# Six attentions in a row: all projections of five of them as three float32r products, x in 11 slots, transposes on 64 rows

## The chip, the cores and the metric

One core of one Trainium2 chip runs the whole program. The metric is device time in microseconds (us). Before the change the median of three runs is 2460.05 us (2456.91 to 2465.18).

## The reference

Sixteen sequences of 256 tokens with 256 features pass through six attentions of 16 heads (16 features each), with residuals, layer norms and three feed-forward blocks between. Attentions 0, 1, 3 and 5 take keys and values from a second input (the context), attentions 2 and 4 from x itself. Cut to its core:

```python
x  = x + attn0(x, ctx, masks) @ Wo0.T + bo0;      x = norm0(x)          # q, k, v with biases
x  = ln(x + attn1(x, ctx) @ Wo1.T + bo1)                                # q, k, v with biases
x  = ln(x + tanh(x @ w1.T + b1) @ w2.T + b2)                            # 1024 hidden
x1 = ln(x + attn2(x, x, causal) * m);             # length found from energies of query 0
x2 = ln(x1 + attn3(x1, ctx * m1) * m1)            # length found in the same way
x  = ln(x2 + (relu(x2 @ fc1.T + b) * m @ fc2.T + b) * m)                # 256 hidden
q  = ln(x, g_sa, b_sa);  q = q + attn4(q, q) @ sa_wo.T;  q = ln(q, g_qca, b_qca)
k, v = ln(ctx, g_kca, b_kca), ln(ctx, g_vca, b_vca)
q  = q + attn5(q, k, v) @ ca_wo.T
out = q + relu(ln(q, g_out, b_out) @ ffn_w1.T + b1) @ ffn_w2.T + b2      # 1024 hidden
```

Each attention is softmax(Q K^T / 4) V for every head. All is float32.

## The kernel before

A **unit** is one sequence in one attention: n = 16 a + u, 96 units. Scores are computed twice: once with queries in rows (`nat`, eight head pairs), from which VectorE takes the row maxima; the negated maxima (`nmt`, transposed) are then written by GpSimd's DMAs into rows of `q_st`, and the scores with keys in rows (`st`) come out shifted. ScalarE takes their exponential into `pt`, and `pvg` multiplies it by the values and a column of ones. `pvout` copies the sums out, `otr` transposes them back to tokens in rows (there they are divided), `ott` turns them again, and `opr` is the output projection of attentions 0, 1, 4 and 5.

The projections are `pq`, `pk`, `pvv` (queries, keys, values). They read x and the context transposed: `xtr` and `ctr` transpose with a matmul against the identity. `both_rows` issues the two halves of a projection. In a **plain** projection each half is a float32 matmul on 128 rows for each of two blocks of 128 features; the profile shows every one of them as two records. In a **three-product** projection (`SPLIT_X`, attentions 2 and 4) x and weights are each held as a float32r part, rounded (`xT_hi`, `qkv_hi`), and the rest (`xT_lo`, `weights_lo`), and the products hi·hi, hi·lo and lo·hi are summed. These are matmuls on 64 rows, two side by side into two banks of PSUM, each half of the projection going over both banks, so a second half waits until the first is through. The low part is made by VectorE from PSUM and the rounded part (`xtl`, L1265), so the transposed tile's banks stay taken until it has run. The feed-forwards of attentions 1 and 5 are already computed so.

The order of work is a table, `STEPS`: for each attention, each step has a position relative to 8 n (eight positions are one unit), with own positions for VectorE (d), ScalarE (a), GpSimd (g) and for the second half of a projection (q). `plan` lays all units on one axis, and each engine executes its steps in the order of its positions; units overlap by some six units. `Order` assigns the eight PSUM banks in that order, always the longest unused. A kind that is listed in `WIDE` takes two neighbouring banks. `keeps` and `RELEASE` say which steps hold their banks until a later step gives them back. SyncE issues all DMAs except the shifts, also in one order. x of all 16 sequences stays in the SBUF tile `xn`.

## Time and profile before

| what | us |
|---|---|
| median of three runs | 2460.05 |
| profiled execution (first to last instruction) | 2468.1 |
| TensorE busy in it | 2353.1 |
| VectorE busy | 1891.6 |
| ScalarE busy | 1453.6 |
| GpSimd busy | 1100.0 |

The profiled execution is 0.33% above the median of the runs. TensorE's matmuls run overlapped, so the busy time of a group is not what it costs; the distance from one start to the next in the order of time is. Idle time of an engine that is not the bottleneck costs nothing.

### The profile page before, as it was taken

How to read it: one execution, taken by the hardware profiler on the slowest of the kernel's cores; microseconds unless marked ns; L12 is line 12 of the kernel's file. 1: busy time of each engine (PE TensorE's matmuls, PEld its weight loads, DVE VectorE, ACT ScalarE, POOL GpSimd, SP SyncE). 2: the span in 40 equal slices, each digit the busy share in tenths (PEclk: the TensorE clock that was granted, in tenths of full speed). 3: DMA queues.
4: the chain of work that ended last, by engine and by line, in shares of the span. 5: the costliest groups of instructions: out<-in, count | busy, mean ns of one | idle time of the engine just before them, and what ended most of it. 6: DMA issues, size and time to landing. Idle time of an engine off the chain costs nothing.

```text
span 2468.1 us, 74288 instructions
## 1 busy us (share of the span) xinstructions
PE 2353.1 (95%) x29536; PEld 1830.1 (74%) x29536; DVE 1891.6 (77%) x4532; ACT 1453.6 (59%) x2321; POOL 1100.0 (45%) x1606
## 2 busy tenths in 40 slices
PE   6999999999999999999999999998999999999997
PEld 5777776788888778788766666666666678888876
DVE  6999998767777766777788888876788776666662
ACT  2545455555555554555566777665666677666664
POOL 1333433434444443554456787864234443333220
PEclk8999999999999999999999999999999999999999
DMA  7544433211111111322233222223222221111120
GB/s 204 135 123 116 108 91 95 91 64 67 64 63 61 45 56 49 116 89 89 87 104 101 93 82 91 73 77 127 90 86 86 94 72 60 60 63 64 60 84 14
DMA packets 138423, 209.26 MB, mean 85 GB/s; under 512 B 43857, under 2 KB 52321, under 8 KB 138082
## 3 DMA queue, kind: packets, MB, share of 16 engines
q1 hardware_dynamic: 113506, 201.03, 24.9%
q0 software_dynamic: 24576, 3.49, 1.1%
q8 instruction: 238, 3.90, 0.7%
q14 instruction: 103, 0.84, 0.1%
HBM read 40.70 MB, written 4.19 MB: 18 GB/s over the span
## 4 chain that ended last, share of the span: by engine, by line
PE 82%; DVE 9%; DMA 3%; issue 3%; ACT 2%; POOL 2%; SPq 0%; DVEq 0%; ACTq 0%
PE ps L685 20%; PE ps L688 14%; PE ps L928 12%; PE ps L757 9%; PE ps L1027 8%; PE ps L739 7%; PE ps L675 4%; DVE mx L1384 3%; PE ps L747 2%; DMA q_st<-shifts_t 2%; PE ps L678 2%; PE ps L762 2%; POOL q_st L1511 1%; PE ps L857 1%; ACT pt L1112 1%
## 5 line engine op out<-in xcount | busy, mean ns | idle before, releaser
L1112 ACT ACTIVATE pt<-ps 128x1024 f32<-128x1024 f32 (+1 forms) x768 | 751.6, 990 | 353.1 <-PE ps L757 235.8
L1511 POOL DMA_DIRECT2D q_st<-shifts_t x768 | 457.0, 600 | 825.8 <-DVE shifts_t L1396 824.8
L1384 DVE TENSOR_REDUCE mx<-ps 128x4 f32<-128x1024 f32 x560 | 675.6, 1217 | 182.8 <-PE ps L739 170.9
L757 PE MATMUL ps<-q_st,k_st 64*128 64x256 f32 (+1 forms) x3072 | 360.7, 316 | 32.2 <-DMA q_st<-shifts_t 20.8
L928 PE MATMUL ps<-pt,vaug 128*32 128x256 f32 (+1 forms) x6144 | 366.3, 377 | 3.6 <-ACT vT L1101 1.3
L739 PE MATMUL ps<-k_st,q_st 64*128 64x256 f32 (+1 forms) x3072 | 333.5, 300 | 17.4 <-ACT pt L1112 4.5
L757 PEld LDWEIGHTS ps<-q_st,k_st 64*128 64x128 f32 x3072 | 234.0, 187 | 134.8 <-issue 68.4
L739 PEld LDWEIGHTS ps<-k_st,q_st 64*128 64x128 f32 x3072 | 235.9, 188 | 71.0 <-issue 40.4
L928 PEld LDWEIGHTS ps<-pt,vaug 128*32 128x32 f32 x6144 | 182.6, 110 | 123.7 <-issue 17.2
L1162 ACT ACTIVATE hT<-ps,cols 128x256 f32<-128x256 f32 x288 | 121.1, 474 | 181.2 <-PE ps L688 126.3
L1027 PE MATMUL ps<-down_hi,hT_r 64*128 64x256 f32 x2048 | 210.4, 284 | 7.0 <-DVE hT_r L1300 6.6
L1557 POOL TENSOR_TENSOR xn<-xn,tiles 128x512 f32<-128x512 f32 x128 | 164.9, 1288 | 91.3 <-DVE xn L1194 67.4
L1027 PEld LDWEIGHTS ps<-down_hi,hT_r 64*128 64x128 f32 x2048 | 173.3, 186 | 17.3 <-issue 8.5
L688 PE MATMUL ps<-xF_hi,up_hi 64*128 64x256 f32 x1024 | 163.2, 304 | 12.5 <-DVE xF_lo L1284 3.6
L1496 POOL TENSOR_SCALAR rstd<-mv 128x2 f32<-128x2 f32 x144 | 33.0, 229 | 316.4 <-DVE mv L1189 311.2
L1119 ACT ACTIVATE ote<-ps 128x512 f32<-128x512 f32 x192 | 115.0, 599 | 94.0 <-PE ps L928 94.0
L1558 POOL TENSOR_TENSOR xn<-xn,tiles 128x512 f32<-128x512 f32 x128 | 164.6, 1286 | 10.0
L688 PE MATMUL ps<-xF_lo,up_hi 64*128 64x256 f32 x1024 | 151.2, 278 | 0.0
L688 PE MATMUL ps<-xF_hi,weights_lo 64*128 64x256 f32 x1024 | 151.1, 278 | 0.0
L1027 PE MATMUL ps<-weights_lo,hT_r 64*128 64x256 f32 x1024 | 149.7, 279 | 0.0
L685 PE MATMUL ps<-weights,cT 128*128 128x256 f32 x512 | 138.4, 396 | 0.0
L688 PEld LDWEIGHTS ps<-xF_hi,up_hi 64*128 64x128 f32 x1024 | 103.3, 185 | 33.4 <-PE ps L688 17.8
(154 smaller groups left out, 4799.6 us busy)
## 6 DMA issues: line engine op xcount, KB each, us to landing
q_st<-qk SPq DMA_DIRECT2D x576, 128.0 KB
k_st<-qk SPq DMA_DIRECT2D x576, 128.0 KB, 2.1
q_st<-shifts_t POOLq DMA_DIRECT2D x768, 4.0 KB, 1.9
weights<-in_weights SPq DMA_DIRECT2D x19, 512.0 KB, 4.6
cT<-in_ctx_t SPq DMA_DIRECT2D x32, 256.0 KB, 2.9
cn<-in_ctx SPq DMA_DIRECT2D x32, 256.0 KB, 2.8
xT<-in_x_t SPq DMA_DIRECT2D x16, 256.0 KB, 3.1
xn<-in_x SPq DMA_DIRECT2D x16, 256.0 KB, 3.4
```

Of the source, the lines that this page charges most:

```text
L685: return nc.tensor.matmul(out[:, swap, :], lhs[swap], rhs[swap], start=start, stop=stop)
L688: last = nc.tensor.matmul(out[:, half, :], lhs[half][rows], rhs[half][rows], start=start and not swap, stop=stop and bool(swap))
L739: return nc.tensor.matmul(scores_of(e)[:, j, hf, 0:keys], lhs, rhs, start=hf == 0, stop=last)
L757: return nc.tensor.matmul(scores_of(e)[:, j, kh, 0:S - q0], lhs, rhs, start=kh == first, stop=last)
L928: last = nc.tensor.matmul(bank[32 * j:32 * j + 32, c * S + q0:(c + 1) * S], vaug[:, rot, kh, slot, :], pt[:, at_p, side, kh * S:(kh + 1) * ...
L1027: last = nc.tensor.matmul(out[:, th, :], hT_r[rows, c + at, th * P:(th + 1) * P], down[rows, ch, :], start=step == 0 and c == 0 and at == ...
L1112: nc.scalar.activation(pt[:, g % PT_SLOTS, :, 0:used], scores_of(e).rearrange("p j a b -> p j (a b)")[:, :, 0:used], ACT.Exp, scale=SCALE) ...
L1162: last = nc.scalar.activation(part[:, 2 * (i % 2) + c, :], bank[:, c, :], ACT.Tanh if a == 1 else ACT.Relu, bias=col("u" + str(a), 2 * i + c))
L1384: last = nc.vector.reduce_max(out, found, AX)
L1511: nc.gpsimd.dma_start(rows[:, b], shifts_t[32 * b:32 * b + 32, i, :]).then_inc(split_in[rot][i], 16)
L1557: link(nc.gpsimd.tensor_tensor(x, x, tile2("g" + name), ALU.mult))
L1558: nc.gpsimd.tensor_tensor(x, x, tile2("b" + name), ALU.add).then_inc(ln_done, 1)
```

## The change

- `pq`, `pk`, `pvv` of attentions 1, 3 and 5 and `opr` of 1, 4 and 5 become three-product projections. That is 12 kinds of 16 units, 192 projections, each with 24 matmuls on 64 rows in the place of 4 on 128 rows (8 records). Along TensorE's whole order, L685's 1248 matmuls become 480 and L688's 5376 become 9984.
- Their inputs get low parts: `xtl` now runs for attentions 1 to 5, and new are `ctl` (the context, attentions 1, 3 and 5) and `otl` (before `opr`). In attention 1 the context arrives transposed by DMA and ScalarE rounds it (`chi`). Weights of all these are split by VectorE ahead (`WSP`). In attention 5 the two gains of the context's norm go into the weights and its two biases into constants made once (`kvb`), so that one transposed context serves keys and values; the value's evacuation goes from ScalarE to VectorE there.
- `otr` of attentions 1 to 5 transposes on 64 rows: 160 steps with 8 matmuls of 64 columns for 4 of 128.
- x is kept in 11 slots. After each attention's last norm SyncE writes it to DRAM (`stx`, 80 times 256 KB) and reads it back for the next attention (`ldx`, 80 more).
- Banks are given in pairs that begin at an even number, and a step that needs one bank takes one whose partner is taken.
- All positions of `STEPS` are new.

```diff
-WIDE = {"nat": range(NA), "st": range(NA), "pq": (2, 4), "pk": (2, 4), "pvv": (2, 4),
+WIDE = {"nat": range(NA), "st": range(NA), "pq": range(1, NA), "pk": range(1, NA), "pvv": range(1, NA), "opr": (1, 4, 5),
         "ff1": (1, 5), "ff2": (1, 5), "ff2a": (1, 5),
-        "xtr": (1, 2, 3, 4, 5), "xff": (1, 3, 5), "ctr": (3, 5), "ott": (1, 4, 5), "pvt": (0,)}
+        "xtr": (1, 2, 3, 4, 5), "xff": (1, 3, 5), "ctr": (3, 5), "otr": range(1, NA), "ott": (1, 4, 5), "pvt": (0,)}
 SCALED_LN = (2, 3, 4)
 ALIGN = 32
-SPLIT_X = (2, 4)
+SPLIT_X = (1, 2, 3, 4, 5)
 SPLIT_H = (1, 5)
+SPLIT_O = (1, 4, 5)
+SELF = (2, 4)
+XW = 11
...
-    0: [("ldt", 0, -18.3636), ("pq", 0, -11.6913, {"q": -10.2153, "a": -10.4312}), ("pql", 0, -10.0394), ("pk", 0, -9.935,
...
+        0: [("ldt", 0, -18.1461), ("pq", 0, -12.9239, {"q": -12.7772, "a": -12.4925, "d": -82.5324}), ("pql", 0,
...
-WSP = {1: (-62, -54, -46, -38, 10, 12, 14, 16), 2: (-38, -30, -22), 4: (-32, -24, -16),
-       5: (-36, -32, -28, -24, -20, -16, -12, -8)}
+WSP = {1: (("d", 0, -62), ("d", 1, -54), ("d", 2, -46), ("d", 3, -38), ("q", 0, -34), ("k", 0, -30), ("v", 0, -26),
+           ("o", 0, -22), ("u", 0, 10), ("u", 1, 12), ("u", 2, 14), ("u", 3, 16)),
+       2: (("q", 0, -38), ("k", 0, -30), ("v", 0, -22)),
+       3: (("q", 0, -38), ("k", 0, -30), ("v", 0, -22)),
+       4: (("q", 0, -40), ("k", 0, -32), ("v", 0, -24), ("o", 0, 4)),
+       5: (("q", 0, -64), ("k", 0, -60), ("v", 0, -56), ("d", 0, -52), ("d", 1, -48), ("d", 2, -44), ("d", 3, -40),
+           ("u", 0, -36), ("u", 1, -32), ("u", 2, -28), ("u", 3, -24), ("o", 0, 16))}
...
+        add(8 * n - (12 if a == 0 else 20), "ldx", n, 0)
...
+RELEASE = {"pvout": "pvg", "len": "e0", "pql": "pq", "pkl": "pk", "xtl": "xtr", "xfl": "xff", "ctl": "ctr", "otl": "ott"}
+
+
+def no_release(e):
+
+    return e[0] == "xfl" and attention(e[1]) == 5 or e[0] == "ctl" and attention(e[1]) == 1
...
                 if wide(e):
-                    first = min((b for b in age if b + 1 in age), key=lambda b: (max(age[b], age[b + 1]), b))
+                    first = min((b for b in age if b % 2 == 0 and b + 1 in age), key=lambda b: (max(age[b], age[b + 1]), b))
                     banks = [first, first + 1]
                 else:
-                    banks = [min(age, key=age.get)]
+                    banks = [min(age, key=lambda b: (b ^ 1 in age, age[b]))]
...
-        return (kind in ("pvg", "e0", "pq", "pk") or kind == "xtr" and a in SPLIT_X
-                or kind == "xff" and a == 1)
+        return (kind in ("pvg", "e0", "pq", "pk", "xtr") or kind == "ott" and a in SPLIT_O
+                or kind == "ctr" or kind == "xff" and a == 1)
...
+        xn = sb("xn", [P, XW, 2, D])
...
+                        if n >= XW:
+                            sp.wait_ge(*x_out(n - XW))
+                            if attention(n - XW) in (1, 2):
+                                sp.wait_ge(msk_done, nth(("msk", n - XW, 0)))
+                        if a > 0:
+                            sp.wait_ge(*x_out(n - B))
+                        sp.dma_start(xn[:, n % XW], t["x"][u] if a == 0 else kept[u]).then_inc(x_loaded[n % XW], 16)
+                    elif kind == "stx":
+                        sp.wait_ge(ln_done, scaled(n, {1: 1, 3: 2}.get(a, 0)))
...
+                            x_hi, x_lo = (xT_hi[:, rot], xT_lo[:, rot]) if qk == 0 or a in SELF else (cT_hi[:, rot], cT_lo[:, rot])
                             for dk in range(2):
                                 w_hi, w_lo = ([part_w[:, dk, j * P:(j + 1) * P] for j in range(2)] for part_w in (hi, lo))
                                 both_rows(e, part, w_hi, [x_hi[:, dk, :]] * 2, dk == 0, False)
                                 both_rows(e, part, w_hi, [x_lo[:, dk, :]] * 2, False, False)
                                 last = both_rows(e, part, w_lo, [x_hi[:, dk, :]] * 2, False, dk == 1)
...
+                    elif kind == "kvb":
+
+                        pe.wait_ge(w_loaded[a], 16 * len(w_pieces(a)))
+                        pe.wait_ge(const_loaded, 64)
+                        bank = open_bank(e)
+                        wk, wv = w("k5", D), w("v5", D)
...
+                                nc.tensor.matmul(bank[:, j:j + 1], wk[:, dk, j * P:(j + 1) * P], col("bk", dk), start=dk == 0 and j == 0,
+                                                 stop=False)
+                        for dk in range(2):
+                            last = nc.tensor.matmul(bank[:, S:2 * S], col("bv", dk).to_broadcast([P, P]), wv[:, dk, :], start=False,
+                                                    stop=dk == 1)
+                        filled(e, last)
...
+                        if a in SPLIT_O:
+                            lo, hi = w("o" + str(a), D, weights_lo), upper_w("o" + str(a))
+                            for dk in range(2):
+                                s_hi, s_lo = ([part_x[:, dk, th * P:(th + 1) * P] for th in range(2)] for part_x in (ot_hi, ot_lo))
+                                both_rows(e, part, s_hi, [hi[:, dk, :]] * 2, dk == 0, False)
+                                both_rows(e, part, s_hi, [lo[:, dk, :]] * 2, False, False)
+                                last = both_rows(e, part, s_lo, [hi[:, dk, :]] * 2, False, dk == 1)
+                            filled(e, last, part)
+                            continue
...
+                            wait_out(act, ("kvb", n, 0))
+                        if a == 1 or a == 5 and kind == "pk":
                             for j in range(2):
                                 last = nc.scalar.activation(dst[:, j * S:(j + 1) * S], bank[:, j, :], ACT.Identity,
-                                                            bias=col(kind[1] + "1", j))
...
+                    elif kind == "chi":
+                        act.wait_ge(cT_loaded[rot], 16 * nth(("ldt", n, 0), lambda m, j: m % 2 == n % 2))
+                        if u >= 2:
+                            wait_filled(act, ("pk", n - 2, 0))
+                            wait_filled(act, ("pvv", n - 2, 0))
+                        nc.scalar.activation(cT_hi[:, rot], cT[:, rot], ACT.Copy).then_inc(c_rounded, 1)
                     elif kind == "cmk":
...
-                        if a == 3:
-                            last = nc.scalar.activation(blocks_of(cT[:, rot]), bank, ACT.Copy)
-                        else:
-
-                            for dst, g, b in ((cT[:, rot], "gk", "bk"), (vT[:, rot], "gv", "bv")):
-                                for dk in range(2):
-                                    last = nc.scalar.activation(blocks_of(dst[:, dk:dk + 1, :]), bank[:, 2 * dk:2 * dk + 2], ACT.Identity,
-                                                                scale=col(g, dk), bias=col(b, dk))
-                        out_of_bank(e, last)
+                        nc.scalar.activation(blocks_of(cT_hi[:, rot]), bank, ACT.Copy).then_inc(c_rounded, 1)
...
+                    elif kind == "ctl" and a == 1:
+                        dve.wait_ge(c_rounded, nth(("chi", n, 0)))
+                        nc.vector.tensor_tensor(cT_lo[:, rot], cT[:, rot], cT_hi[:, rot].bitcast(F32), ALU.subtract).then_inc(c_split, 1)
+                    elif kind == "ctl":
+
+                        e = ("ctr", n, 0)
+                        bank = read_bank(e)
+                        wait_filled(dve, ("pk", n - 2, 0))
+                        wait_filled(dve, ("pvv", n - 2, 0))
+                        dve.wait_ge(c_rounded, B + nth(e))
+                        out_of_bank(e, nc.vector.tensor_tensor(blocks_of(cT_lo[:, rot]), bank, blocks_of(cT_hi[:, rot]).bitcast(F32), ALU.subtract))
+                    elif kind == "otl":
+
+                        e = ("ott", n, 0)
+                        bank = read_bank(e)
+                        wait_filled(dve, ("opr", n - 1, 0))
+                        dve.wait_ge(o_rounded, nth(e, lambda m, j: attention(m) in SPLIT_O))
+                        out_of_bank(e, nc.vector.tensor_tensor(blocks_of(ot_lo[:]), bank, blocks_of(ot_hi[:]).bitcast(F32), ALU.subtract))
                     elif kind == "xfl" and a == 1:
 
...
+                            bank = bank.rearrange("p (f q) g (s w) -> p f g q s w", f=2, w=32)
+                            own = rec[:, i].rearrange("p f (g q s) -> p f g q s", q=2, g=2)
+                            link(nc.vector.reciprocal(own, bank[:, :, :, :, :, HD]))
+                        if scaled_out(e):
                             dve.wait_ge(msk_done, nth(("msk", n - B, 0)))
+                            link(nc.vector.tensor_tensor(rec[:, i], rec[:, i], tmask[:, u, a - 2, :].unsqueeze(2).to_broadcast([P, 2, H // 2]),
+                                                         ALU.mult))
 
```

The positions of `stx` are 54.9, 42.7, 49.9, 60.6 and 62.9 in attentions 0 to 4. `ldx` of unit n + 11, which takes the same slot, stands at 88 - 20 = 68 on the same scale.

TensorE in attention 3, before. `cT` is the context transposed, `xT` is x, `ote` the attention's sums; L685 is a plain projection, L675 a transpose on 128 rows, L678 one on 64, L739 and L757 are `nat` and `st`:

```order
L739 MATMUL ps<-k_st,q_st 128x256 x4
L685 MATMUL ps<-xT,weights 128x256 x2
L678 MATMUL ps<-ident,cn 128x64 x8
L757 MATMUL ps<-q_st,k_st 128x256 x4
L928 MATMUL ps<-pt,vaug 32x256 x16
L739 MATMUL ps<-k_st,q_st 128x256 x8
L757 MATMUL ps<-q_st,k_st 128x256 x4
L675 MATMUL ps<-ident,ote 128x128 x4
L685 MATMUL ps<-cT,weights 128x256 x4
L757 MATMUL ps<-q_st,k_st 128x256 x4
L678 MATMUL ps<-ident,xn 128x64 x8
```

The same attention after (L747 is a three-product projection, L800 and L818 are `nat` and `st`, L993 is `pvg`):

```order
L993 MATMUL ps<-pt,vaug 32x256 x8
L818 MATMUL ps<-q_st,k_st 128x256 x4
L747 MATMUL ps<-xT_hi,qkv_hi 128x256 x2
L747 MATMUL ps<-xT_lo,qkv_hi 128x256 x2
L747 MATMUL ps<-xT_hi,weights_lo_50 128x256 x2
L747 MATMUL ps<-xT_hi,qkv_hi 128x256 x2
L747 MATMUL ps<-xT_lo,qkv_hi 128x256 x2
L747 MATMUL ps<-xT_hi,weights_lo_50 128x256 x2
L800 MATMUL ps<-k_st,q_st 128x256 x4
L747 MATMUL ps<-cT_hi,qkv_hi 128x256 x2
L747 MATMUL ps<-cT_lo,qkv_hi 128x256 x2
L747 MATMUL ps<-cT_hi,weights_lo_50 128x256 x2
```

The halves of the projections of values and of queries are now in turn with each other and with `nat` and `st`; each is six rows of two matmuls where it was one row of two.

VectorE in attention 3, before. `mx` are the row maxima, `rec` and `on` the division after `otr`, `shifts` the step `nmt`:

```order
L1408 RECIPROCAL rec<-ps 128x16
L1425 SCALAR_TENSOR_TENSOR on<-ps,tmask,rec 128x128 x2
L1186 BN_STATS stats<-xn 128x6 x2
L1189 BN_AGGR mv<-stats 128x2 x2
L1384 TENSOR_REDUCE mx<-ps 128x2x2
L1263 TENSOR_TENSOR qk<-ps,qk 128x512
L1393 TENSOR_SCALAR shifts<-mx 128x2x8
L1394 SCALAR_TENSOR_TENSOR shifts<-mx,shifts 128x2x8
L1396 STREAM_TRANSPOSE shifts_t<-shifts 128x32
L1384 TENSOR_REDUCE mx<-ps 128x2x2
```

And after:

```order
L1498 TENSOR_REDUCE mx<-ps 128x2x2
L1583 SCALAR_TENSOR_TENSOR xn<-ps,tmask,xn 128x256 x2
L1269 BN_STATS stats<-xn 128x6 x2
L1272 BN_AGGR mv<-stats 128x2 x2
L1356 TENSOR_TENSOR xT_lo<-ps,xT_hi 128x512
L1498 TENSOR_REDUCE mx<-ps 128x2x2
L1367 TENSOR_TENSOR cT_lo<-ps,cT_hi 128x512
L1507 TENSOR_SCALAR shifts<-mx 128x2x8
L1508 SCALAR_TENSOR_TENSOR shifts<-mx,shifts 128x2x8
L1510 STREAM_TRANSPOSE shifts_t<-shifts 128x32
```

Two writes of a low part, `xT_lo` and `cT_lo`, now stand about the maxima and ahead of `nmt`; attention 3 had neither.

SyncE in attention 1, before (`qk` are the queries and keys that go to their stacks):

```order
L587 DMA cT<-in_ctx_t 128x512
L624 DMA q_st<-zeros 4x4x256
L628 DMA q_st<-qk 32x2x512 x3
L628 DMA k_st<-qk 32x2x512 x3
L624 DMA q_st<-zeros 4x4x256
L628 DMA q_st<-qk 32x2x512 x3
L628 DMA k_st<-qk 32x2x512 x3
```

And after. `kept` is the DRAM copy of x:

```order
L682 DMA q_st<-zeros 4x4x256
L686 DMA q_st<-qk 32x2x512 x3
L686 DMA k_st<-qk 32x2x512 x6
L665 DMA kept<-xn 128x512
L662 DMA xn<-kept 128x512
L682 DMA q_st<-zeros 4x4x256
L686 DMA q_st<-qk 32x2x512 x3
L636 DMA cT<-in_ctx_t 128x512
L682 DMA q_st<-zeros 4x4x256
L686 DMA q_st<-qk 32x2x512 x3
L686 DMA k_st<-qk 32x2x512 x6
```

The store and the reload of x stand between the DMAs that place queries and keys (`qk`); before, the same DMAs followed each other.

## Rows read from the trace of the kernel before

**Rows 1.** The page: busy time by engine, and the chain's shares.

```profile
PE 2353.1 (95%) x29536; PEld 1830.1 (74%) x29536; DVE 1891.6 (77%) x4532; ACT 1453.6 (59%) x2321; POOL 1100.0 (45%) x1606
...
PE 82%; DVE 9%; DMA 3%; issue 3%; ACT 2%; POOL 2%; SPq 0%; DVEq 0%; ACTq 0%
```

**Rows 2.** Windows, one per attention (us, engines' busy us (instructions), clock, DMA, GB/s).

```profile
46.00:418.00 372.00, 369.68 (x4396) 279.24 (x4396) 348.41 (x1157) 188.02 (x233) 144.95 (x203) 1.00 0.44 113
418.00:915.00 497.00, 482.84 (x6020) 391.18 (x6018) 363.17 (x772) 278.59 (x491) 217.10 (x276) 1.00 0.19 64
915.00:1270.00 355.00, 341.96 (x5852) 279.33 (x5851) 271.68 (x709) 188.94 (x299) 173.26 (x252) 1.00 0.26 87
1270.00:1625.00 355.00, 343.05 (x3397) 244.04 (x3395) 302.24 (x632) 250.55 (x391) 264.09 (x399) 1.00 0.26 89
1625.00:1955.00 330.00, 303.36 (x3631) 223.75 (x3627) 258.68 (x527) 210.85 (x293) 140.02 (x236) 0.96 0.28 94
1955.00:2400.00 445.00, 433.96 (x5434) 349.38 (x5432) 300.31 (x614) 301.18 (x546) 146.38 (x220) 1.00 0.20 68
```

**Rows 3.** TensorE in order of time: start us, us, line, operands, records.

```profile
703.67 0.40 PE L739 MATMUL ps<-k_st,q_st 64*128 64x256 f32 x4
703.91 0.38 PE L688 MATMUL ps<-xF_hi,up_hi 64*128 64x256 f32 x2
...
724.50 0.40 PE L739 MATMUL ps<-k_st,q_st 64*128 64x256 f32 x4
724.83 1.13 PE L685 MATMUL ps<-xT,weights 128*128 128x256 f32 x4
...
728.48 0.51 PE L757 MATMUL ps<-q_st,k_st 64*128 64x256 f32 x4
```

**Rows 4.** The same, attention 3: a lone half of a plain projection.

```profile
1380.57 0.40 PE L739 MATMUL ps<-k_st,q_st 64*128 64x256 f32 x4
1380.90 1.13 PE L685 MATMUL ps<-xT,weights 128*128 128x256 f32 x4
1381.96 0.47 PE L678 MATMUL ps<-ident,cn 64*128 64x64 f32 x8
```

**Rows 5.** The chain of waits, attention 4: start us, us, what.

```profile
1702.12 0.71 PE ps L688 x12
1702.83 0.23 PE ps L739 x4
1703.07 0.91 PE ps L688 x12
```

**Rows 6.** TensorE in order of time, attention 2: three products, halves adjacent.

```profile
1034.11 0.37 PE L688 MATMUL ps<-xT_hi,qkv_hi 64*128 64x256 f32 x2
...
1036.01 0.43 PE L739 MATMUL ps<-k_st,q_st 64*128 64x128 f32 x4
```

**Rows 7.** The same: a transpose on 128 rows, and one on 64.

```profile
713.15 0.66 PE L675 MATMUL ps<-ident,ote 128*128 128x128 f32 x4
713.74 0.39 PE L1027 MATMUL ps<-down_hi,hT_r 64*128 64x256 f32 x2
...
716.41 0.47 PE L678 MATMUL ps<-ident,xn 64*128 64x64 f32 x8
716.71 0.41 PE L678 MATMUL ps<-ident,on 64*128 64x64 f32 x8
```

**Rows 8.** Groups by line: the write of a low part.

```profile
L1273 DVE TENSOR_TENSOR xT_lo<-ps,xT_hi 128x512 fp32r<-128x512 f32 x32 | 22.1, 692 | 22.4 <-ACT xT_hi L1141 22.1
```

**Rows 9.** Waits of TensorE in attention 4: us, times, longest.

```profile
PE ps L757 <- DMA q_st<-shifts_t: 14.7, 13, 3.9
```

**Rows 10.** The window where attention 5's weights arrive.

```profile
1680.00:1700.00 20.00, 15.68 (x185) 10.85 (x182) 12.68 (x32) 10.08 (x14) 9.87 (x18) 0.83 0.57 189
```

**Rows 11.** DMA by kind and by issue (count, KB, us to landing).

```profile
DMA packets 138423, 209.26 MB, mean 85 GB/s; under 512 B 43857, under 2 KB 52321, under 8 KB 138082
...
xn<-in_x SPq DMA_DIRECT2D x16, 256.0 KB, 3.4
```

315 lines of the change are left out of this document (172 added, 143 removed), and 119 rows, old and new, of tables (STEPS, USERS).

## Prediction

> **What bounds the kernel now.** I read the page first. TensorE is busy for 95% of the span and holds 82% of the chain that ends last; VectorE follows at 77% and holds 9% [rows 1]. Then the windows, cut at the first exponential of each attention [rows 2]. The reader is to see two things. TensorE is full in attention 0 (369.7 of 372 us) and nearly so in 1, 2, 3 and 5, and only attention 4 has a hole of 26.6 us (330 - 303.4) with a clock of 0.96. And VectorE is close behind in attention 0 (348.4 of 372, or 94%) and in attention 3 (302.2 of 355, 85%). So what a change takes from TensorE counts in full, except where VectorE is next. Last I read TensorE's order of time, where the distance between starts is the price of a step [rows 3 to 7]. The profiled execution took 2468.1 us, 0.33% above the median of 2460.05; I sum against the first and scale at the end.
>
> **Price of a projection.** Plain, halves adjacent: from 724.83 to 728.48 stand two projections, 3.65 us, so 1.83 each [rows 3]. Going into one costs more than going into a three-product one: the `nat` ahead of it takes 0.33 us (724.50 to 724.83) against 0.24 (703.67 to 703.91) [rows 3]. So 1.92. A lone plain half takes 1.06 us (1380.90 to 1381.96), after a `nat` of 0.33 [rows 4]: 1.15 with its entry, and 2.30 for a projection with its halves apart. Along the order of before, 104 of the 192 projections have adjacent halves and 88 have them apart: 104 x 1.92 + 88 x 2.30 = 402 us. Halves that stand beside another plain projection share an entry and an exit, which I put at 0.2 us for some 80 of them, leaving 386 us.
>
> Three products, halves apart by one `nat`: 0.71 + 0.91 = 1.62 us [rows 5]. Adjacent, the second half waits for the first to leave the two banks: 1034.11 to 1036.01, 1.90 us, so nothing is won on 1.83 to 1.92 [rows 6]. What the change wins thus hangs on the order, and the new one puts work between the halves of 155 of the 192, and of all 34 that were adjacent in attentions 2 and 4; 37 stay adjacent, 31 of them in attention 5. 155 x 1.62 + 37 x 1.90 = 321 us. The gain is 65 us, and 34 x 0.28 = 10 us on the old ones.
>
> **Transposes.** One `otr` on 128 rows takes 0.59 us (713.15 to 713.74), one transpose on 64 rows 0.30 (716.41 to 716.71) [rows 7]. That is 0.29, and 0.38 with the entry of 0.09; I take 0.33 for each of 160, or 53 us (46 to 61).
>
> **By attention**, projections and transposes together: attention 1 gains 64 x 2.01 - (61 x 1.62 + 3 x 1.90) = 24, and 32 x 0.33 = 11 for its transposes, 35 us. Attention 2: 9 + 11 = 20. Attention 3: 18 + 11 = 29. Attention 4: 6 + 11 = 17. Attention 5: 64 x 2.01 - (33 x 1.62 + 31 x 1.90) = 16, and 11, 27. In all 128 us of TensorE.
>
> Part of it is a matter of modes: along the order, changes between work on 64 rows and on 128 rows or 32 columns fall from 1182 to 701. The `nat` before a plain half costs 0.09 us more than one before three products [rows 3], which for 481 changes would be 43 us, already inside the prices above. The Trainium skill (TensorEngine Tiling, Key Properties) says that changing the tiling mode drains the engine; by that rule the 43 us are real wherever the steps stand, and if the dearer `nat` comes from something else, the sum loses up to 43 us.
>
> **Where VectorE takes it back.** A low part is one write of 0.692 us [rows 8]. Added are 48 for x, 48 for the context, 48 for the sums, 100 us in all, and 16 evacuations of values in attention 5. In attention 3, 14 `xtl` and 14 `ctl` fall between the first `nat` of that attention and the next: 302.2 + 28 x 0.692 = 321.6 us. VectorE reached 93.7% of attention 0 [rows 2], the highest of any window; at this share attention 3 takes 343 us, not the 326 that TensorE would allow. I take 343, a gain of 12 in the place of 29. It could be 0, if its present 85% is what the waits between the engines leave it (321.6 / 0.85 = 378 would even be slower by 23), or 29. In attention 1 VectorE goes to 363.2 + 14 x 3 x 0.692 = 392 us of 462, or 85%; in attention 4 to 258.7 and some 20 of low parts and weight splits, of 313, or 89%; in attention 5 it stays under 80%. There TensorE covers it. Attention 0 has no change of its own on TensorE, but four weight splits (two passes each, by the nearest row 0.692 a pass) and four first low parts, 8 us on an engine that is at 94% beside a TensorE at 99%: I charge 5 (0 to 8).
>
> **What lies beside other work.** ScalarE has 301 of 445 us in attention 5 at most (68%) [rows 2]; 16 `chi` are new and attention 5 loses three of its four copies per unit of the context, so it is not dearer. GpSimd has its steps in nearly the old order. `kvb` is six matmuls once. The DRAM copy of x adds 160 DMAs of 256 KB, 42 MB to 209, each some 3.4 us to landing [rows 11]; a store stands 10 or more positions behind its norm, a reload seven behind the store of the slot's last user, in units of 2.6 to 4 us a position, so neither should hold SyncE. If it did, the queries and keys behind it in that queue would be late, then `nat`. Even pairs of banks cost nothing by themselves, since most steps now take pairs. At the end of the last unit `otl` adds 0.7 us to a chain with nothing beside it, and the start as much: 2 us.
>
> **Sum.** 35 + 20 + 12 + 17 + 27 = 111, less 5, less 2: 104 us. 2468.1 - 104 = 2364, and times 2460.05 / 2468.1 that is 2356 us.
>
> **Rivals.**
> *Evacuation becomes the bound.* Waits for VectorE and ScalarE show in more than attention 3, since both get more to write and TensorE comes sooner. For it speaks attention 4, whose hole is there although VectorE is at 78% only, and where 14.7 us are waits for the shifts, that is, for the chain maxima, `nmt`, DMA [rows 2, 9]. Against it speaks attention 0, where both engines are full. Half of 35 + 20 + 17 + 27 is 50, nothing in attention 3, less 7: 43 us, 2417 us. Beside it: the Trainium skill (TensorEngine Tiling, PSUM Bottleneck) says that tiling speeds up TensorE but not the evacuation of PSUM, which may become the bottleneck; attention 3 is where rows 2 say so too.
> *The new positions also close the hole.* Attention 3 gives all 29, the 26.6 us of attention 4 go, and its clock, 0.96 with idle stretches between [rows 2, 10], comes back to 1.00 for some 5 more: 104 + 17 + 27 + 5 = 153, 2308 us.
> *The DRAM copy delays the shifts.* When attention 5's weights arrive, the DMA share is 0.57, TensorE is busy for 15.7 of 20 us and the clock is 0.83 [rows 10]. If x's two transfers do a quarter of this to each of the 80 units of attentions 1 to 5, 1.2 us each, 96 of the 104 us are gone: 2452 us, the same as before. Against it: a unit moves 2.2 MB now and 0.5 more then, and attention 0 runs full with a DMA share of 0.44 [rows 2].
> *TensorE waits for the low parts, and the change is slower.* The pair of banks of a transposed tile stays taken until VectorE has written the low part, and the projection behind needs that part. A write is 0.69 us, and the wait of VectorE for ScalarE's rounding was 22.4 us in 32, 0.70 each [rows 8]. If TensorE stands through both at 144 new low parts, that is 200 us: 2468 - 104 + 200 = 2564, scaled 2556. It turns the sign from 0.72 us per low part on. Against it: attentions 2 and 4 already work so, and attention 2 has TensorE at 96% [rows 2].
>
> **Chances.** Forecast 0.53, with a range of its own of 2332 to 2382 (the bounds of the transposes, of attention 3 and of 0). Evacuation 0.20. Hole closed 0.13. DRAM copy 0.06. Slower 0.08. For eight times in ten I take 2315 to 2422, which leaves out the last rival and part of the third and second. About 0.3% can be told from no change: faster 0.53 + 0.20 + 0.13 = 0.86, same 0.06, slower 0.08.
>
> **What would show each step.** In the profile after: L747 in twelves at 0.71 to 0.8 us where halves are apart; L737 at 0.3 us for eight; attention 1's window near 462 us, attention 2's near 335, attention 3's near 343 with VectorE at 93% or more and TensorE waiting for it, attention 4's near 313, attention 5's shorter by 27; VectorE's busy time near 2010 us. No wait of TensorE for `xn<-kept`. Wrong it is if the lone halves of three products cost 0.9 us or more, if a window other than attention 3's keeps its length, or if idle time of TensorE grows past 115 us in all.

## The result and the profile after

The changed kernel takes 2444.39 us (median of 5 runs, 2437.78 to 2447.74), beside 2460.05 of the kernel before in the same rounds: a ratio of 0.9925, with an interval of 0.9904 to 0.9947. (The two medians by themselves give 0.9936, within that interval.) It is faster, by 16 us, or less than 1%. 104 us had been forecast.

The page after, the lines that answer to [rows 1]: busy time by engine, and the shares of the chain that ended last (SPq is SyncE's queue, issuing or waiting to issue).

```profile
PE 2241.8 (92%) x33260; PEld 1833.0 (75%) x33260; DVE 2033.2 (83%) x4704; ACT 1442.4 (59%) x2291; POOL 1107.8 (45%) x1606
...
PE 69%; DVE 12%; SPq 5%; ACT 4%; DMA 4%; issue 4%; POOL 1%; DVEq 0%; ACTq 0%; POOLq 0%
```

TensorE's busy time fell by 111 us (2353.1 to 2241.8). The span fell by 24 (2468.1 to 2443.7). So TensorE now stands idle for 202 us in the place of 115, and SyncE, which had 0% of the chain, has 5%. TensorE gave most of what was asked of it (128 us by the forecast's distances), and other things took it back.

The windows after, cut at the first exponential of each attention. The first is the start, the last attention 5 with the end.

```profile
0.00:52.00 52.00, 26.84 (x154) 19.69 (x154) 31.64 (x86) 6.00 (x9) 4.94 (x11) 0.84 0.71 198
52.00:434.00 382.00, 373.03 (x4452) 272.47 (x4452) 352.23 (x1155) 184.70 (x234) 144.07 (x199) 0.99 0.45 119
434.00:895.00 461.00, 431.13 (x6831) 376.61 (x6825) 397.83 (x769) 280.95 (x494) 217.58 (x272) 0.98 0.26 87
895.00:1286.00 391.00, 347.11 (x6320) 297.64 (x6314) 293.94 (x765) 191.90 (x308) 176.45 (x255) 0.93 0.31 102
1286.00:1635.00 349.00, 324.64 (x4156) 242.31 (x4156) 320.73 (x689) 250.87 (x386) 263.17 (x399) 0.97 0.36 114
1635.00:1937.00 302.00, 280.05 (x4148) 222.32 (x4144) 274.80 (x539) 210.39 (x293) 161.00 (x259) 0.98 0.39 130
1937.00:2444.00 507.00, 459.01 (x7226) 401.93 (x7222) 362.01 (x705) 317.61 (x573) 140.63 (x216) 0.98 0.22 73
```

The cuts of [rows 2] lie up to 9 us behind the first exponentials, and its last window ends before the end. With both kernels cut exactly at the first exponentials, this is the difference of each stretch beside the forecast's own terms:

| stretch | before | after | change | forecast |
|---|---|---|---|---|
| start | 46.6 | 52.3 | +6 | +1 |
| attention 0 | 367.6 | 381.7 | +14 | +5 |
| attention 1 | 492.1 | 461.3 | -31 | -35 |
| attention 2 | 356.0 | 390.7 | +35 | -20 |
| attention 3 | 355.8 | 349.6 | -6 | -12 |
| attention 4 | 330.4 | 301.3 | -29 | -17 |
| attention 5 and end | 519.7 | 506.8 | -13 | -26 |

The reader is to see that one row, attention 2, holds 55 of the 80 us between the forecast's span (2364) and this one. Its granted clock is 0.93, where every other attention has 0.97 or more. The waits of that window say why. First TensorE's (who waited for what: us in all, times, longest):

```profile
PE ps L737 <- DMA xn<-kept: 28.9, 10, 4.3
PE ps L818 <- DMA q_st<-shifts_t: 5.6, 4, 2.2
```

L737 is the transpose of x, and it waits for the reload from DRAM, ten times in this window, each time some 3 us. Then SyncE's own waits in the same window after, and in that of before:

```profile
SPq L686 <- PE ps L823: 147.4, 28, 14.7
```

```profile
SPq L644 <- PE ps L762: 72.3, 14, 12.0
SPq L624 <- PE ps L762: 70.9, 14, 11.8
```

L823 after and L762 before add the causal mask and so end each `st` of this attention. L686 places queries and keys, L624 is the zeros ahead of the queries, L644 the length penalties. SyncE already stood for 143 us in attention 2 before the change, since it may only write half of a unit's queries, keys and penalties once the `st` steps that read that half in the unit two before are through. Nothing behind it was urgent then. Now the reload of x is behind it. The chain of waits from 1085 to 1135 us shows one round (start us, us, what):

```profile
1097.84 0.29 PE ps L818 x4
1099.94 0.77 PE ps L747 x12
1101.22 0.57 SPq L686
1101.84 0.60 SPq L686
1102.48 0.59 SPq L686
1103.12 0.58 SPq L665
1103.80 0.55 SPq L704
1104.39 0.54 SPq L704
1105.04 0.59 SPq L682
1105.67 0.58 SPq L686
1106.29 1.19 SPq L686
1107.52 0.59 SPq L686
1108.23 2.86 DMA xn<-kept
1111.13 0.69 PE ps L737 x8
```

L818 is `st`. When it is done, SyncE issues ten DMAs at about 0.6 us each (L686 queries and keys, L665 the store of x, L704 the length penalties, L682 zeros), then the reload, which needs 2.86 us to land, and only then does the transpose start. The same round stands at 1084.74 and 1131.80, 23.5 us apart. The eight units in the middle of attention 2 took 19.7 us each before and take 22.5 now (18.7 to 26.7).

### The profile page after: what moved, and what is told of

Same layout as the page of the kernel before. It is cut to its first block, busy times and chain, and to the rows that moved or that the text cites. A ratio compares the mean times of both kernels' runs of the same rounds, so it can differ in the third digit from the quotient of the medians.

```text
span 2443.7 us, 82384 instructions
## 1 busy us (share of the span) xinstructions
PE 2241.8 (92%) x33260; PEld 1833.0 (75%) x33260; DVE 2033.2 (83%) x4704; ACT 1442.4 (59%) x2291; POOL 1107.8 (45%) x1606
## 4 chain that ended last, share of the span: by engine, by line
PE 69%; DVE 12%; SPq 5%; ACT 4%; DMA 4%; issue 4%; POOL 1%; DVEq 0%; ACTq 0%; POOLq 0%
PE ps L747 22%; PE ps L993 11%; PE ps L1103 8%; PE ps L818 7%; PE ps L800 6%; PE ps L744 5%; PE ps L737 4%; DVE mx L1498 3%; SPq L686 3%; PE ps L808 3%; PE ps L823 2%; DMA xn<-kept 2%; DMA q_st<-shifts_t 1%; ACT pt L1193 1%; ACT hT_r L1243 1%
## 5 line engine op out<-in xcount | busy, mean ns | idle before, releaser
L1193 ACT ACTIVATE pt<-ps 128x1024 f32<-128x1024 f32 (+1 forms) x768 | 743.9, 992 | 368.7 <-PE ps L818 160.9
L818 PE MATMUL ps<-q_st,k_st 64*128 64x256 f32 (+1 forms) x3072 | 354.6, 312 | 37.8 <-DMA q_st<-shifts_t 15.5
L993 PE MATMUL ps<-pt,vaug 128*32 128x256 f32 (+1 forms) x6144 | 379.0, 383 | 3.6 <-DVE qk L1343 1.6
L800 PE MATMUL ps<-k_st,q_st 64*128 64x256 f32 (+1 forms) x3072 | 350.5, 308 | 32.8 <-DVE on L1537 15.1
L818 PEld LDWEIGHTS ps<-q_st,k_st 64*128 64x128 f32 x3072 | 240.1, 190 | 121.0 <-issue 67.9
L800 PEld LDWEIGHTS ps<-k_st,q_st 64*128 64x128 f32 x3072 | 245.5, 192 | 81.8 <-issue 37.1
L993 PEld LDWEIGHTS ps<-pt,vaug 128*32 128x32 f32 x6144 | 181.1, 112 | 125.7 <-issue 16.3
L1103 PE MATMUL ps<-down_hi,hT_r 64*128 64x256 f32 x2048 | 213.9, 287 | 16.8 <-DVE hT_r L1401 16.3
L1668 POOL TENSOR_TENSOR xn<-xn,tiles 128x512 f32<-128x512 f32 x128 | 165.4, 1292 | 134.3 <-DVE xn L1277 92.1
L1103 PEld LDWEIGHTS ps<-down_hi,hT_r 64*128 64x128 f32 x2048 | 175.4, 189 | 23.1 <-DVE hT_r L1401 12.3
L1669 POOL TENSOR_TENSOR xn<-xn,tiles 128x512 f32<-128x512 f32 x128 | 170.2, 1330 | 10.0
L747 PE MATMUL ps<-xF_hi,up_hi 64*128 64x256 f32 x1024 | 162.3, 295 | 5.4 <-DVE xF_lo L1385 3.6
L747 PE MATMUL ps<-xF_lo,up_hi 64*128 64x256 f32 x1024 | 155.2, 280 | 0.0
L747 PE MATMUL ps<-xF_hi,weights_lo 64*128 64x256 f32 x1024 | 155.1, 280 | 0.0
L1103 PE MATMUL ps<-weights_lo,hT_r 64*128 64x256 f32 x1024 | 150.7, 282 | 0.0
L747 PE MATMUL ps<-xT_hi,qkv_hi 64*128 64x256 f32 x896 | 145.8, 305 | 3.5 <-ACT pt L1193 1.5
L1401 DVE TENSOR_TENSOR hT_r<-hT,hT_r 128x512 fp32r<-128x512 f32 x128 | 96.5, 754 | 55.8 <-ACT hT_r L1243 55.2
```

The source lines that it names most:

```text
L747: last = nc.tensor.matmul(out[:, half, :], lhs[half][rows], rhs[half][rows], start=start and not swap, stop=stop and bool(swap))
L800: return nc.tensor.matmul(scores_of(e)[:, j, hf, 0:keys], lhs, rhs, start=hf == 0, stop=last)
L818: return nc.tensor.matmul(scores_of(e)[:, j, kh, 0:S - q0], lhs, rhs, start=kh == first, stop=last)
L993: last = nc.tensor.matmul(bank[32 * j:32 * j + 32, c * S + q0:(c + 1) * S], vaug[:, rot, kh, slot, :], pt[:, at_p, side, kh * S:(kh + 1) * ...
L1103: last = nc.tensor.matmul(out[:, th, :], hT_r[rows, c + at, th * P:(th + 1) * P], down[rows, ch, :], start=step == 0 and c == 0 and at == ...
L1193: nc.scalar.activation(pt[:, g % PT_SLOTS, :, 0:used], scores_of(e).rearrange("p j a b -> p j (a b)")[:, :, 0:used], ACT.Exp, scale=SCALE) ...
```

## The experiments

One kernel starts from the kernel before, all others from the changed kernel. These have the first edit, called **A** (or another number in its place), and are compared with its ratio of 0.9789. Attentions are cut at their first exponentials throughout. The interval of A's ratio is 0.9758 to 0.9821. Where the interval of another run overlaps it, the difference of the totals is not clear of the noise, and what counts is the attention that the edit touches.

**A: the reload of attention 2 six positions earlier.**

```diff
-        add(8 * n - (12 if a == 0 else 20), "ldx", n, 0)
+        add(8 * n - (12, 20, 26, 20, 20, 20)[a], "ldx", n, 0)
```

> The changed kernel with one number different: in attention 2 the reload of x stands at 8n - 26 in SyncE's order in the place of 8n - 20, that is, ahead of the placement of unit n - 2's queries and keys, which waits for scores (st) that end only some 9 us before x is transposed. Theory A (the reload is late because it queues behind ten issues of 0.6 us each that are released by TensorE itself): TensorE's 28.9 us of waits for xn<-kept in attention 2 go, the clock of that window returns from 0.93 to about 0.99, and attention 2 goes from 391 to about 350 us: 2444 - 40, about 2404 us. Theory B (the DMA traffic of the copy and the extra work of VectorE make attention 2 long wherever the reload stands): attention 2 stays above 380 us and the time above 2435 us.

Measured: 2408.40 us, ratio 0.9789 (0.9758 to 0.9821). One number in a table gives 33 us. The waits for x are gone but for one of 0.6 us, and attention 2 takes 354 us for 391, with the clock at 0.98. Attention 2 in the kernel before, in the changed kernel and in A:

```profile
906.30:1262.30 356.00, 344.53 (x5940) 282.84 (x5940) 270.01 (x717) 188.22 (x300) 175.76 (x257) 1.00 0.25 85
895.30:1286.00 390.70, 346.81 (x6312) 297.34 (x6309) 293.68 (x764) 191.86 (x308) 176.15 (x255) 0.93 0.31 101
890.90:1244.50 353.60, 330.64 (x6312) 283.03 (x6309) 293.20 (x764) 192.03 (x307) 175.76 (x255) 0.98 0.33 111
```

The same 6312 records of TensorE are busy for 16 us less in A than in the changed kernel, with the clock at 0.98 for 0.93, and its idle time fell by 21 us. Beside the kernel before, however, A is only 2 us shorter here. What TensorE still waits for in this window:

```profile
PE ps L818 <- DVE mx L1496: 6.1, 6, 1.9
PE ps L818 <- DMA q_st<-shifts_t: 5.9, 6, 1.8
```

**23 positions in the place of 26.** The edit is the same line with `(12, 20, 23, 20, 20, 20)`.

> The changed kernel with attention 2's reload of x at 23 positions ahead: between 20 (the changed kernel, 2444 us, 12 waits of the transposes for x, 29.5 us) and 26 (2408 us, none). Theory (what counts is whether the reload stands ahead of the queries and keys whose wait holds SyncE for up to 15 us): 23 lies ahead of the second qin of the unit two before (at 8 - 4.1 - 24 = 20.1 behind, 12.1 in terms of its own), so most of the 36 us are won, 2408 to 2420. Rival (each position of lead gives its part): half, 2424 to 2430.

Measured: ratio 0.9783 (0.9755 to 0.9811), the same as with 26. Three positions, some 7 us here, give all of it, so the gain does not grow with the lead. It fits the queue: these three positions carry the reload past the queries that wait. A move by one position, which would show the very place, was not run.

**The reload earlier in every attention.** `(12, 24, 30, 26, 23, 22)`.

> As the run with attention 2's reload at 26 positions ahead, and the reload of x earlier in every attention: 24, 30, 26, 23 and 22 positions ahead of its unit in attentions 1 to 5 in the place of 20, 26, 20, 20 and 20. Theory (only attention 2's reload stood behind a wait that was long enough to reach TensorE): nothing more to win, 2400 to 2416 us, since that run showed no wait of TensorE for x at all. Rival (the other attentions lose hidden time to it too, through the queries and keys behind it in SyncE's queue): attentions 1 and 3 to 5 get shorter by 2 us each or more, 2400 us or less. Second rival (a reload that stands too early waits for the store of its slot's last user and holds what is behind it): over 2416.

Measured: 2422.36 us, ratio 0.9826 (0.9806 to 0.9846). The expectation had 2400 to 2416 us, and its second rival, a reload that stands too early, over 2416. Nothing is won in the others (attention 3: 3.5 us shorter; 4: 4 longer), and attention 2, at 30, loses 14 us against A, with units that vary from 17.8 to 23.8 us. No single wait of its trace accounts for that, and SyncE's waits there are not for a store of x, as the second rival wants; why it is so irregular stays open.

**The DRAM copy written twice.**

```diff
-        kept = nc.dram_tensor("kept", (B, P, 2, D), F32, kind="Internal").ap()
+        kept = nc.dram_tensor("kept", (B, P, 2, 2, D), F32, kind="Internal").ap()
...
-                        sp.dma_start(xn[:, n % XW], t["x"][u] if a == 0 else kept[u]).then_inc(x_loaded[n % XW], 16)
+                        sp.dma_start(xn[:, n % XW], t["x"][u] if a == 0 else kept[u][:, 0]).then_inc(x_loaded[n % XW], 16)
...
-                        sp.dma_start(kept[u], xn[:, n % XW]).then_inc(x_kept[n % XW], 16)
+                        sp.dma_start(kept[u], xn[:, n % XW].unsqueeze(1).to_broadcast([P, 2, 2, D])).then_inc(x_kept[n % XW], 16)
```

> As the run with the reload early in 2, and each store of x into the DRAM copy writes it twice, 512 KB in the place of 256, by one issue: 80 x 0.26 = 21 MB more, nothing more in SyncE's queue. Theory (what the copy costs is its place in the queue, not its traffic): within 4 us of 2408. Rival (traffic: the 42 MB of the copy slow down the queries, keys and shifts): the copy's time grows by half, and where that is 20 us of the missing 48, 10 us or more are added, 2418 to 2430.

Measured: 2420.27 us, ratio 0.9828 (0.9807 to 0.9849). That is 9 or 10 us above A where the theory had under 4; the time lies in the rival's range. The two intervals overlap, but attention 2 takes 364 us here, and 351 to 355 in the nine traces that have this reload's lead (23 or 26) and neither more traffic nor another pairing of banks. So something did cost 10 us there. As attention 2 also moved by 14 us in the last run, without any more traffic, it need not be the traffic itself. If it is, the copy's own 42 MB would in proportion cost some 20 us, an estimate, beside the 33 that one place in the queue costs. A kernel without the copy's traffic was not run, so what the traffic costs stays open.

**The transposes of the sums back on 128 rows.**

```diff
-        "xtr": (1, 2, 3, 4, 5), "xff": (1, 3, 5), "ctr": (3, 5), "otr": range(1, NA), "ott": (1, 4, 5), "pvt": (0,)}
+        "xtr": (1, 2, 3, 4, 5), "xff": (1, 3, 5), "ctr": (3, 5), "ott": (1, 4, 5), "pvt": (0,)}
```

With it go the order of the heads and the form of the division, as in the kernel before. So `otr` takes a single bank again in place of a pair, and attentions 2 and 3 lose L1526, of which more below.

> As e1_x_early_in_2, with the transposes of otr of attentions 1 to 5 back on 128 rows (and with them the order of heads in the value's slots and the division as before the change). It prices that part alone against e1_x_early_in_2. If a transpose costs what the prediction took (0.33 us each, 160 of them), it is 45 to 55 us slower than e1. If the gain of TensorE is lost to others' waits in most attentions, it is less than 20 us slower.

Measured: 2477.11 us, ratio 1.0053 (1.0029 to 1.0077), 65 us slower than A (0.0264 of 2460). Attention 3 is 28 us longer, attention 5 13. The forecast's term for these transposes was 53 us. TensorE's busy time rose by 50 us (2222.4 to 2272.4), and its idle time by 21; the latter is not the transposes' price but what the other banks and the other division do, as I read it.

**The kernel before, with only these transposes on 64 rows** (the inverse edit, in the kernel before).

> The kernel before with one part of the change alone: the transposes of otr of attentions 1 to 5 on 64 rows, with the order of heads that goes with them; positions, projections and banks as before. If the price in the prediction holds and TensorE bounds, 160 x 0.33 = 53 us less, about 2407 us. If its two banks in the place of one, in an order that was not made for it, cause waits, the gain is under 25 us.

Measured: 2499.20 us, ratio 1.0158 (1.0131 to 1.0186), 39 us slower than the kernel before. The same part is worth 65 us inside the change and costs 39 outside it. TensorE's busy time fell by 27 us here (2353.1 to 2325.7), but its idle time rose from 115 to 170 us. That positions and banks were not laid out for the pairs is my reading of it; no run changes the one without the other.

**The old bank rule.**

```diff
-                    first = min((b for b in age if b % 2 == 0 and b + 1 in age), key=lambda b: (max(age[b], age[b + 1]), b))
+                    first = min((b for b in age if b + 1 in age), key=lambda b: (max(age[b], age[b + 1]), b))
...
-                    banks = [min(age, key=lambda b: (b ^ 1 in age, age[b]))]
+                    banks = [min(age, key=age.get)]
```

> As e1_x_early_in_2, with the banks of PSUM given as before the change: any two neighbours, and the longest unused for a single one. If the even pairs cost (transposes wait 0.9 us in each unit of attentions 1 and 5 for VectorE's evacuation of ff2), those waits, 25 us in the changed kernel, shrink, and it is 10 to 25 us faster than e1. If the even pairs are of use to an order of steps that was made for them, it is slower by 10 us or more, with waits for evacuations in several attentions.

Measured: 2482.89 us, ratio 1.0087 (1.0058 to 1.0117), 73 us slower than A. The rule (even pairs, and single steps on a bank whose partner is taken, both lines together) is worth that much with this order.

**Low parts as slivers.**

```diff
-                        out_of_bank(e, nc.vector.tensor_tensor(blocks_of(cT_lo[:, rot]), bank, blocks_of(cT_hi[:, rot]).bitcast(F32), ALU.subtract))
+                        out_of_bank(e, nc.vector.tensor_tensor(blocks_of(cT_lo[:, rot])[..., 0:1], bank[..., 0:1], blocks_of(cT_hi[:, rot]).bitcast(F32)[..., 0:1], ALU.subtract))
```

(and so `xT_lo` and `ot_lo` from attention 3 on.) This kernel leaves out all but 8 of the 512 columns of each of these writes, which then take 0.17 us for 0.69; waits and banks stay.

> Left out: in attentions 3, 4 and 5 the low parts of x, of the context and of the sums are written for one of 32 rows only (the rest keeps old values); every wait and every bank stays as it is, and so does TensorE's work. About 14 writes of x and 14 of the context in attention 3, 16 of each in 5, and 16 of the sums in 4 and 5 then cost some 0.15 us in the place of 0.69. Against the run with the reload early in 2 (2408 us). Theory VectorE (it sets attention 3 and holds part of 4 and 5): 28 x 0.54 = 15 us less in attention 3 and 5 to 10 in 4 and 5 each, 2375 to 2385. Rival TensorE (VectorE's time lies beside TensorE's everywhere): under 3 us in each, 2400 to 2408. Rival low part (TensorE stands through each write): all 110 or so of them, 60 us, 2350.

Measured: 2402.40 us, ratio 0.9742 (0.9707 to 0.9776), 11.6 us below A, with overlapping intervals (the profiled executions differ by 5 us), between the two expectations. Attention 3 is 4 us shorter, where VectorE's theory wanted 15; VectorE is busy there for 310.5 us in place of 320.4. For 112 writes that are nearly gone this is at most some 0.10 us each. The time of the writes of low parts is nearly all hidden.

**The halves in attention 5 apart.**

```diff
-        ("opr", 0, 18.9696, {"q": 18.9942, "d": 19.3331})
+        ("opr", 0, 18.9696, {"q": 19.1271, "d": 19.3331})
...
-        ("pvv", 0, 1.1651, {"q": 1.5039, "a": 5.0767, "d": 2.3378})
+        ("pvv", 0, 1.1651, {"q": 1.7336, "a": 5.0767, "d": 2.3378})
```

> As the run with the reload early in 2, and in attention 5 a nat step between the two halves of 28 more projections (14 of the output, 14 of the values), whose halves stood adjacent. Theory TensorE (attention 5 is TensorE's, and an adjacent half waits 0.28 us for the first): 28 x 0.28 = 8 us less, 2400. Rival (the idle time of attention 5 is what other engines leave, and takes up what TensorE is given): within 2 us of 2408. Second rival (banks held longer make later steps wait): slower than 2412.

Measured: 2431.10 us, ratio 0.9856 (0.9818 to 0.9893), 16 us slower: the second rival. A unit of attention 5 takes 31.0 us in the place of 29.7. The waits of a second half for the first fell there from 30 to 5, as meant. But two show that were not there:

```profile
PE ps L800 <- ACT hT_r L1243: 9.3, 13, 0.7
PE ps L818 <- ACT hT_r L1243: 7.0, 13, 0.7
```

The projection now holds its pair over one step more, all later steps get other pairs, and `nat` and `st` land on banks that ScalarE has not yet emptied. 0.28 us were to be won per projection and 1.3 per unit were lost. This is the second case in which an edit that is right by the price of the step loses by the banks.

**The bank that ff2 has just left.** In attentions 1 and 5 the trace after shows one wait in each steady unit, 29 times 0.88 us, and no `otr` of the kernel before has one like it. TensorE in order of time, and VectorE beside it:

```profile
727.12 0.28 PE L1103 MATMUL ps<-down_hi,hT_r 64*128 64x256 f32 x2
728.28 0.46 PE L737 MATMUL ps<-ident,ote 64*128 64x64 f32 x8 [0.88 <-DVE xn L1588]
728.52 0.51 PE L818 MATMUL ps<-q_st,k_st 64*128 64x256 f32 x4
```

```profile
727.44 0.69 DVE L1588 TENSOR_TENSOR xn<-ps,xn 128x512 f32<-128x512 f32 x1 [0.33 <-PE ps L1103]
```

L1103 ends `ff2`; L1588 takes it out of PSUM; the second `otr` (L737 on `ote`) has nothing to do with either, but stands until L1588 has ended. It was given the very same pair. A pair's age is counted from the step that first takes it, `ff2a`, and `ff2` adds to it for half a unit; when it lets go, the pair looks like the longest unused.

```diff
             if kind == "ff2" and attention(n) != 3:
+                turn = [b for b in turn if b not in held[tail]] + held[tail]
                 held.pop(tail)
```

> As the run with attention 2's reload at 26 positions ahead, and the pair of banks that ff2 has just filled goes to the end of the list of longest unused ones (before it kept the age of the step that first took it, so the next step, the second otr of attentions 1 and 5, got it at once). Theory (29 waits of 0.88 us of the second otr for ff2's evacuation, 25.5 us, stand on TensorE's path): 20 to 27 us less, 2381 to 2390, the units of attention 1 from 29.4 to 28.5 and of attention 5 from 29.7 to 28.9 us. Rival (VectorE is what is late there, and the wait appears at the next step that needs a bank): under 5 us, 2403 to 2412.

Measured: 2391.62 us, ratio 0.9683 (0.9641 to 0.9725), 26 us below A by the ratios. The 29 waits are gone, a unit of attention 1 takes 28.7 us for 29.4, one of attention 5 29.0 for 29.7. By the two profiled executions the gain is smaller, 14 us, with 5 in attention 1 and 11 in attention 5: each unit got back 0.7 of the 0.88 us.

**The same for every pair that is given back**, by a low part (below) or a second half.

```diff
-                del held[RELEASE[kind], n, i]
+                given = held.pop((RELEASE[kind], n, i))
+                turn = [b for b in turn if b not in given] + given
```

> As the run before this one, and a pair also goes to the end of the list when a low part has freed it or when both halves of a projection are through. Theory (the age of a pair should be that of its last use): no slower than the ff2 rule alone, 2375 to 2390. Rival (along the order 429 steps then take a pair that was used at most two steps before, in the place of 88: the other pairs are held, and the rule picks too young ones): slower than that by 20 us or more, 2400 to 2450.

Measured: 2562.12 us, ratio 1.0389 (1.0361 to 1.0417), 171 us slower than with `ff2` alone. Its longest waits are for evacuations that have just begun:

```profile
PE ps L740 <- DVE mx L1501: 34.4, 40, 1.7
PE ps L803 <- ACT pt L1196: 31.9, 35, 1.2
```

The age of last use sounds right and is wrong as a rule here. What counts is whether the evacuation will be over. That a pair which is sent to the end too early leaves only younger ones, with four pairs in all, is my explanation; the expectation's count (429 steps on a pair used at most two steps before, for 88) speaks for it.

**The small instruction that GpSimd holds up.** In attention 3 `nat` waits for the division (`on`), up to 2 us, and such units take 24.1 us where others take 21.3. VectorE, GpSimd and TensorE at one of these places, after:

```profile
1431.97 0.26 DVE L1523 RECIPROCAL rec<-ps 128x16 f32<-128x16 f32 x1 [0.44 <-PE ps L737]
1432.26 2.05 DVE L1526 TENSOR_TENSOR rec<-rec,tmask 128x16 f32<-128x16 f32 x1
1434.35 0.49 DVE L1537 TENSOR_TENSOR on<-ps,rec 128x128 f32<-128x128 f32 x2
```

```profile
1430.58 2.40 POOL L1622 DMA_DIRECT2D q_st<-shifts_t  x4
1433.00 1.28 POOL L1668 TENSOR_TENSOR xn<-xn,tiles 128x512 f32<-128x512 f32 x1
```

```profile
1434.89 0.64 PE L800 MATMUL ps<-k_st,q_st 64*128 64x256 f32 x4 [1.93 <-DVE on L1537]
```

L1526 multiplies 16 numbers per partition and takes 2.05 us, where it takes 0.17 to 0.18 mostly. It ends at 1434.31, when GpSimd's L1668 ends (1434.28). The change brought L1526 in: before, the mask was an operand of the product that reads PSUM. The first try to mend it was to make the mask a scalar operand:

```diff
-                            link(nc.vector.tensor_tensor(rec[:, i], rec[:, i], tmask[:, u, a - 2, :].unsqueeze(2).to_broadcast([P, 2, H // 2]),
-                                                         ALU.mult))
+                            for hf in range(2):
+                                last = nc.vector.tensor_scalar(rec[:, i, hf], rec[:, i, hf], tmask[:, u, a - 2, hf:hf + 1], None, ALU.mult)
+                            link(last)
```

> As the run with attention 2's reload at 26 positions ahead, and in attentions 2 and 3 the reciprocals are scaled with the row mask by two instructions with the mask as a scalar operand in the place of one with two tensor operands from SBUF. That one takes 0.17 us mostly and 1.7 to 2.2 us in seven units of attention 3, always until an operation of GpSimd ends; then the division is late, its bank too, and TensorE's nat waits 1.5 to 2.0 us. Theory (an instruction of VectorE with two tensors from SBUF stands while GpSimd works on SBUF, one with a single tensor does not): the ten waits of attention 3, 14 us, go, less 64 x 0.1 us for the added instructions: 8 to 14 us less, 2394 to 2401. Rival (GpSimd holds any instruction of VectorE that writes SBUF there): within 3 us of 2408 or slower.

Measured: 2422.98 us, ratio 0.9824 (0.9796 to 0.9852), not faster. The two small instructions now take up to 2.39 us together, ten times over 1.5 us, and attention 3 is 17 us longer than in A. The theory of two tensors from SBUF fell: one tensor with a scalar is held too. Other instructions in the profile after narrow it down. Their durations (least, median, most, in ns; operands all in SBUF):

```profile
L1507 DVE TENSOR_SCALAR shifts<-mx x192: 131/166/1257, 44.0 to 2369.8; 128x16 fp32r<-128x16 f32 x192
L1269 DVE BATCH_NORM_STATS2 stats<-xn x288: 385/410/425, 94.5 to 2409.1; 128x6 f32<-128x256 f32 x144
```

A step of `nmt` (L1507, a `tensor_scalar`) is held as well, up to 1.26 us. The statistics of the norms (L1269) are not, though they too have nothing in PSUM and 81 of them start within one of GpSimd's additions of over 1 us. So the form of the instruction counts as well, and having nothing in PSUM is not the whole of it. Those that read PSUM are never held here: L1523 takes 0.26 us at the most and L1537 0.29. The second try puts the mask back into the product from PSUM:

```diff
-                            link(nc.vector.tensor_tensor(rec[:, i], rec[:, i], tmask[:, u, a - 2, :].unsqueeze(2).to_broadcast([P, 2, H // 2]),
-                                                         ALU.mult))
...
-                            last = nc.vector.tensor_tensor(dst, src, by, ALU.mult)
+                            if not scaled_out(e):
+                                last = nc.vector.tensor_tensor(dst, src, by, ALU.mult)
+                                continue
+                            for q in range(2):
+                                last = nc.vector.scalar_tensor_tensor(dst[:, q], src[:, q], tmask[:, u, a - 2, hf:hf + 1], by[:, q],
+                                                                      op0=ALU.mult, op1=ALU.mult)
```

> As the run with attention 2's reload early and ff2's banks at the end of the list (2391.6 us, 0.9683 of the kernel before), and in attentions 2 and 3 the row mask enters the product that reads the sums from PSUM, as in the kernel before: four instructions of 64 columns in the place of two of 128, and the small one with both tensors in SBUF, L1526, is gone. Theory (a VectorE instruction with nothing in PSUM stands until GpSimd's operation ends, one that reads PSUM doesn't): the ten waits of nat in attention 3, 15 us, go, less 64 x 0.1 us: 8 to 14 us faster, a ratio of 0.963 to 0.965. Rival (GpSimd holds every VectorE instruction there, or the division is late for another reason): the ratio stays within 0.002 of 0.968 or rises.

Measured: 2378.97 us, ratio 0.9648 (0.9629 to 0.9667), against 0.9683. The intervals of the two ratios overlap, but the place is plain: attention 3 takes 333 us for 353.5, with the clock at 1.00 for 0.97. First the wait and the group of VectorE with L1526 in place, then both without it:

```profile
PE ps L801 <- DVE on L1538: 15.4, 10, 2.1
```

```profile
L1527 DVE TENSOR_TENSOR rec<-rec,tmask 128x16 f32<-128x16 f32 x31 | 20.7, 669 | 1.1
```

```profile
PE ps L801 <- DVE on L1540: 4.6, 17, 0.6
```

```profile
L1540 DVE SCALAR_TENSOR_TENSOR on<-ps,tmask,rec 128x64 f32<-128x64 f32 x124 | 26.6, 278 | 1.1
```

(L1527 is L1526 a line further down.) The instruction that should cost 0.17 us cost 0.669 in the mean. The product with the mask in it takes 0.278 in all 124.

**The down weights' splits moved from attention 0 to 1.** (On A.)

```diff
-WSP = {1: (("d", 0, -62), ("d", 1, -54), ("d", 2, -46), ("d", 3, -38), ("q", 0, -34), ("k", 0, -30), ("v", 0, -26),
-           ("o", 0, -22), ("u", 0, 10), ("u", 1, 12), ("u", 2, 14), ("u", 3, 16)),
+WSP = {1: (("q", 0, -34), ("k", 0, -30), ("v", 0, -26),
+           ("o", 0, -22), ("u", 0, 10), ("u", 1, 12), ("u", 2, 14), ("u", 3, 16), ("d", 0, 18), ("d", 1, 20), ("d", 2, 22),
+           ("d", 3, 24)),
```

> As the run with attention 2's reload early (0.9789 of the kernel before), and the four splits of attention 1's down weights, which stood in attention 0, stand 18 to 24 positions into attention 1. Theory (attention 0 got 6 us longer since VectorE, at 93% there, has four more splits of the projections' weights to write): attention 0 gets shorter by 3 to 5 us, attention 1 stays, a ratio of 0.977 to 0.9785. Rival (attention 0's loss comes from elsewhere): within 0.001 of 0.979. Second rival (ff2 of attention 1's first unit waits for the late splits): 5 us or more slower.

Measured: 2404.06 us, ratio 0.9751 (0.9732 to 0.9770). Attention 0 is 3.6 us shorter and attention 1 as before, as the theory has it. The ratio lies below what it gave (0.9770 to 0.9785), 9 us below A's with overlapping intervals; the profiled executions differ by 2 us.

**All four together.**

> All four edits together: reload early in attention 2, ff2's banks at the end of the list, the mask in the product from PSUM, the down weights' splits in attention 1. If each does what it does alone, their gains add up: 2344 to 2360 us by a chip whose kernel before takes 2460, a ratio of 0.960 to 0.965, near the 2356 that was forecast. Rival (what one frees another takes back): 0.966 to 0.970.

Measured: 2372.51 us, ratio 0.9630 (0.9611 to 0.9648), which for a kernel before of 2460 us is 2369. That is in the range of ratios that was expected; the times stated beside it (2344 to 2360) do not belong to these ratios, and 2369 lies above them. It is the fastest version: 73 us below the changed kernel by the ratios, with edits to a number, a line of the bank rule, one operand and four positions.

## Why the prediction came out as it did

**Prices of the steps: near.** Halves of three products stand 0.77 us in the chain (1099.94), a transpose of eight takes 0.24 (728.28 to 728.52), and in attention 5 adjacent halves show 30 waits of 0.15. TensorE's busy time fell by 111 us beside a sum of 128 by distances; the 43 us of mode changes in those prices were never tested by themselves. The transposes, forecast at 53, made 50 us of busy time and 65 of time in the one run that takes them out, together with their banks and L1526. The steady units show it too: 31.5 to 29.4 us in attention 1, 31.4 to 29.7 in 5.

**"So neither should hold SyncE": the step that failed.** The forecast compared positions of store and reload with each other and with the landing time of 3.4 us, and found room. It named the case in its next sentence, but with the wrong party behind in the queue: queries and keys behind the reload, where it was the reload behind the queries and keys. The copy's place in the queue was put at 0 us; moving one entry of it gave back 33 of the total, and 37 in attention 2. SyncE's 143 us of waiting in attention 2 stood in the trace of before and were not read. Of the 80 us that are missing against the forecast's span, 55 are in this attention by the table. The expected gain of 20 did not come even in A: 354 us for 356, a gain of 2. By the three lines shown with A, TensorE is busy for 14 us less than before there, with the clock at 0.98 for 1.00, and idle for 12 us more. Its waits in A have 12 us of `st` for the row maxima and the shifts; the kernel before has 5. What makes this attention so touchy is open.

**"Even pairs of banks cost nothing by themselves": wrong by its reason.** The rule was weighed alone. But a rule, an order and a count of steps that hold pairs make one assignment, and in it the second `otr` got the pair of `ff2`: 26 us by the ratios, 16 by the traces (attentions 1 and 5). That is most of what attention 5 fell short of its forecast. That wait stays at 25.5 us under the old rule as well, so it isn't the even pairs that make it, and these are worth 73 us to this order. No line of the trace of before could show it. The assignment itself, which can be followed without any time, would have: a step that takes the pair of the step just ahead of it.

**Attention 3: the size near by luck, a term left out.** 343 us were forecast as VectorE's bound, and it took 349.6, with VectorE at 92%. But 10 us less of VectorE's load (slivers) took only 4 us off, while 14 us less by taking L1526 out (325.3 to 311.7) took 20.5 off. So in the changed kernel it was not the load but where it stood in the way. The term left out was L1526, 32 instructions of this attention that the diff shows. At 0.17 us they are nothing, held up by GpSimd they are 13 to 15 us of TensorE's waits. At 333 us VectorE is busy for 94%, the very share that the forecast had taken as the bound; whether its load holds attention 3 there is open. The Trainium skill (SBUF — State Buffer, Who interferes with whom) says that VectorE and GpSimd share a port pair as an exclusive lock, that an instruction of VectorE with two inputs in SBUF contends with GpSimd's reads, and that `tensor_scalar` can take the pair in a two-port mode, so that the other side fully blocks. The trace agrees in the first (2.05 us, to the end of L1668) and in the last (up to 2.39 us for a pair of `tensor_scalar` of 8 elements), and shows besides that L1526 stood from before GpSimd's operation began, while GpSimd was issuing DMAs.

**Attention 0 and the start.** 14 us where 5 were charged: the splits are 3.6 of them by the run that moves four of them; the rest, and 6 us at the start, where TensorE waits 3.9 us for the first queries and 3.1 for the first shifts, were not followed further.

**The rivals.** *Evacuation becomes the bound*: its sign came, for TensorE waits for VectorE in attentions 1 and 5 too, 25.5 us for L1588 and 16.3 for the low part of the hidden layer (L1401), where the kernel before has 2.4 for the like of the former and 6.6 for the latter. But the first went with an order of banks and not with less work, and slivers gave 11.6 us, not the 60 between this rival's 2417 and the forecast. The waits for L1401 are there in the last version as well (16.4 us) and were not followed. *The hole of attention 4 is closed*: hardly. Attention 4 gave 29 us for the 17 forecast, but 24 of them are TensorE's busy time, at a clock of 0.98 for 0.96; its idle time there went only from 27 to 22 us. Attention 3 gave less and not more. *The DRAM copy*: it had the right part of the change and, for the most of it, the wrong mechanism. Its position in the queue costs 33 us; half as much traffic again showed some 9 more, and whether by the traffic itself is open. *TensorE waits for the low parts*: at most some 0.10 us per low part where 0.72 were needed to turn the sign. The forecast's range, 2332 to 2382, is a little off the bounds that it names (these give 2326 to 2378); the time lies above either.

**What they add up to.** By the ratios, 33 us (reload), 26 (`ff2`'s banks), 9 (L1526) and 9 (splits) are 77, and the four together measured 73 (0.9925 less 0.9630). By the profiled executions it is 38, 14, 14 and 2, or 69, and 82 for the four together (2443.7 to 2361.8). The ratios of the single edits have intervals of 2 to 4 thousandths, 5 to 10 us, to either side, so this says that the gains roughly add and no more. It ends at 2369, 13 us above the forecast of 2356. Part of that nearness is luck: in the last version's trace attention 2 is 16 us longer than forecast and attentions 3 and 4 are 12 and 14 us shorter (351.9, 331.4 and 299.3 us).

## What to carry to other kernels

When a step with a deadline enters a queue that runs in order, read first how long that queue stands at each place in the trace of before: a queue that waits 143 us of 357 has no room behind its wait, however few DMAs it has. When steps change how many banks they hold, follow the assignment through the order for steps that get what the step ahead has just filled, and change one thing at a time against it, since three edits here that were right by the step's own price, or looked so, cost 16, 39 and 171 us by what they did to the rest. And look for small VectorE instructions with `tensor_tensor` or `tensor_scalar` on SBUF alone where GpSimd is busy; here an operand folded into an instruction that reads PSUM was not held.

## What the runs showed of the hardware

- A VectorE instruction of 16 elements per partition, all in SBUF, took 2.05 us in the place of 0.17 while GpSimd worked, and ended with GpSimd's operation. In its scalar form it was held as well, and so was a `tensor_scalar` of `nmt`, up to 1.26 us for 0.17. The norms' statistics (L1269, all in SBUF too) were not: 0.39 to 0.43 us in all, 81 of them begun within an addition of GpSimd. Those that read PSUM, among them the products right behind it, kept their 0.25 to 0.29 us.
- After waits of TensorE of 3 us every 23.5 us its granted clock was 0.93 over attention 2; with the waits gone it was 0.98 and the same 6312 records took 16 us less of busy time.
- SyncE needs about 0.6 us for each DMA that it issues (1101.22 to 1101.84, and on); ten in front of a reload are 7 us, over twice its 2.86 us of transfer.
